# A new order of work within a pair of heads of a Mamba-2 mixer, and of load and scatter in its expert stage

## The diff under test

Four parts. (1) TensorE: the transposes of x move behind the second projection, the first two spreads stand between them, and the spreads 2 and 3 and the states move into the middle of the third projection. (2) ScalarE: the square and the copy of the gate are split and stand at different places, the taps, decays and evictions are interleaved anew; the first convolution's silu waits for the reads of pair j - 1 of the output's operands instead of its gate. (3) VectorE: the multiplication by the gate is a step of its own, for the second half after the first two scalings; the state steps go ahead of the product M. (4) GpSimd in the experts: the load of the down weights for slot i + 2 is issued ahead of the scatter of slot i.

```diff
--- before.py
+++ after.py
@@ -553,26 +553,27 @@
                         outputs(i - 2, 1)
                     if i == 1:
                         table_transposes()
-                    if j < 32:
-                        x_transposes(j, 0)
                     if i < 32:
                         proj(f"x{i}", 1)
                     if j < 32:
-                        x_transposes(j, 1)
+                        x_transposes(j, 0)
                         spread(j, 0)
                         spread(j, 1)
-                    if i < 32:
-                        proj(f"x{i}", 2, lambda: spread(j, 2))
+                        x_transposes(j, 1)
+
+                    def middle():
+                        spread(j, 2)
                         spread(j, 3)
                         states(j)
+
+                    if i < 32:
+                        proj(f"x{i}", 2, middle)
                         proj(f"x{i}", 3, lambda: spread(j, 4))
                         spread(j, 5)
                         proj(f"z{i}", 2)
                         proj(f"z{i}", 3)
                     elif i == 32:
-                        spread(j, 2)
-                        spread(j, 3)
-                        states(j)
+                        middle()
                         spread(j, 4)
                         spread(j, 5)
                 tensor.wait_ge(s_ac, 33)
@@ -643,7 +644,7 @@
                     scalar.wait_ge(s_cv, taps[(k, hf)] + 1)
                     j = int(k[1:]) if k[0] == "x" else 0
                     if j >= 2 and hf == 0:
-                        scalar.wait_ge(s_g, 2 * (j - 1))
+                        scalar.wait_ge(s_Ye, 2 * (j - 1))
                         scalar.wait_ge(s_t1, j - 1)
                     scalar.activation(conv_out(k, hf), acc_half(k, hf), AF.Silu).then_inc(s_sl, 1)
 
@@ -680,10 +681,12 @@
                         scalar.wait_ge(s_Y, 2 * j)
                     scalar.activation(stb[:, :, :], ST[:, :, :], AF.Copy).then_inc(s_stb, 1)
 
-                def gate_out(j):
+                def gate_square(j):
                     scalar.wait_ge(s_g, 2 * j + 2)
                     scalar.wait_ge(s_ac, j + 1)
                     scalar.activation(g2[:, :], gf[:, :], AF.Square).then_inc(s_sq, 1)
+
+                def gate_out(j):
                     if j >= 2:
                         scalar.wait_ge(d_gw[j % 2], 16 * (j // 2))
                     scalar.activation(gw[j % 2][:, :], gf[:, :], AF.Copy,
@@ -738,34 +741,39 @@
                     j = i - 1
                     if i < 32:
                         evict(f"x{i}", 0)
-                    if i >= 2:
-                        gate_out(i - 2)
-                    if i < 32:
                         evict(f"x{i}", 1)
-                        tap(f"x{i}", 0)
                     if j < 32:
                         decay(j, 0)
                         decay(j, 1)
                     if i < 32:
+                        tap(f"x{i}", 0)
+                    if j < 32:
+                        decay(j, 2)
+                    if i >= 2:
+                        gate_square(i - 2)
+                    if j < 32:
+                        decay(j, 3)
+                    if i < 32:
                         evict(f"x{i}", 2)
                     if j < 32:
-                        decay(j, 2)
-                        decay(j, 3)
                         decay_exp(j)
+                        decay(j, 4)
                     if i < 32:
                         evict(f"x{i}", 3)
                     if j < 32:
-                        decay(j, 4)
                         decay(j, 5)
                     if i < 32:
-                        conv_silu(f"x{i}", 0)
+                        tap(f"x{i}", 1)
                     if j < 32:
                         state_cast(j)
                     if i < 32:
-                        tap(f"x{i}", 1)
                         evict(f"z{i}", 2)
+                    if i >= 2:
+                        gate_out(i - 2)
+                    if i < 32:
+                        conv_silu(f"x{i}", 0)
+                        evict(f"z{i}", 3)
                         conv_silu(f"x{i}", 1)
-                        evict(f"z{i}", 3)
                 scalar.wait_ge(s_rv, 1)
                 scalar.activation(rq[:, :], rv[:, :], AF.Sqrt).then_inc(s_rs, 1)
             B.scalar(act)
@@ -845,11 +853,15 @@
                         pYd[:, :], op0=ALU.mult, op1=ALU.add).then_inc(s_Ye, 1)
                     vector.wait_ge(s_v.h, a)
                     vector.wait_ge(s_Ye, 2 * j + hf + 1)
-                    step(vector.tensor_add(t2[hf][:, :], t2[hf][:, :], tE[hf][:, :]))
+                    return s_v.up(vector.tensor_add(t2[hf][:, :], t2[hf][:, :], tE[hf][:, :]))
+
+                def gate(j, hf, m):
+                    vector.wait_ge(s_v.h, m)
                     if hf == 0 and j >= 1:
                         vector.wait_ge(s_gw, j)
                     vector.wait_ge(s_qe, NQ[(f"z{j}", 2 + hf)] + 1)
-                    vector.tensor_mul(gf[:, sl], t2[hf][:, :], sz[j % 2][:, sl]).then_inc(s_g, 1)
+                    vector.tensor_mul(gf[:, 512 * hf:512 * hf + 512], t2[hf][:, :],
+                                      sz[j % 2][:, 512 * hf:512 * hf + 512]).then_inc(s_g, 1)
 
                 vector.memset(raw[0][:, 0:3], 0.0)
                 vector.memset(raw[1][:, 0:3], 0.0)
@@ -909,8 +921,8 @@
                 for i in range(1, 34):
                     j = i - 1
                     if i >= 2:
-                        y_steps(i - 2, 0)
-                        y_steps(i - 2, 1)
+                        gate(i - 2, 0, y_steps(i - 2, 0))
+                        m = y_steps(i - 2, 1)
                     if j < 32:
                         vector.wait_ge(s_t0, j + 1)
                         if j >= 1:
@@ -918,17 +930,20 @@
                         scaled(xddp, pT[0], ddT[:, 0:8, :], j).then_inc(s_e0, 1)
                         vector.wait_ge(s_t1, j + 1)
                         scaled(xdd, pT[1], ddT[:, 8:16, :], j).then_inc(s_e1, 1)
+                    if i >= 2:
+                        gate(i - 2, 1, m)
+                    if j < 32:
                         if j >= 1:
                             vector.wait_ge(s_Y, 2 * j)
                         scaled(xdt, pT[1], dtT, j).then_inc(s_e1, 1)
                     if i < 32:
                         conv(f"x{i}", 0)
                     if j < 32:
+                        state_steps(j)
                         vector.wait_ge(s_E, j + 1)
                         vector.tensor_mul(M[:, :, :], M[:, :, :],
                                           _bc(CBT[:, :, :].rearrange("p c t -> p (c t)"), 1, 2)
                                           ).then_inc(s_M, 1)
-                        state_steps(j)
                     if i < 32:
                         conv(f"x{i}", 1)
                 vector.wait_ge(s_rp, 1)
@@ -1312,9 +1327,9 @@
                     if i + 2 < NT:
                         for j in range(3):
                             load_bank(i + 2, j)
-                    scatter(i)
                     if i + 2 < NT:
                         load_down(i + 2)
+                    scatter(i)
                 gpsimd.wait_ge(d_sc, 16 * NT)
             B.gpsimd(pool)
```

## What the kernel has to compute

```python
def mixer(hidden):                       # hidden = layernorm(x)
    z, xBC, dt = split(hidden @ in_proj_w.T)
    x, Bm, Cm = split(silu(causal_conv1d(xBC, conv_w, conv_b)))
    dt = softplus(dt + dt_bias)
    # by chunks, Acs = cumsum(dt * A):
    Yd = einsum(Cr, Br, exp(segsum(dt * A)), x * dt)          # inside a chunk
    states = einsum(Br, exp(Acs[-1:] - Acs), x * dt)
    state = state * exp(Acs[-1]) + states                     # from chunk to chunk
    Yo = einsum(Cr, state, exp(Acs))
    y = Yd + Yo + x * D
    y = y * silu(z)
    return (y * rsqrt(mean(y * y) + EPS) * norm_w) @ out_proj_w.T

def experts(x):                          # x = layernorm(x)
    scores = sigmoid(x @ router_w.T)
    combine = top 4 of (scores + e_bias), weights scores / their sum
    for e in range(16):
        g, u = split(x @ gate_up_proj[e].T)
        acc += combine[:, e] * (silu(g) * u @ down_proj[e].T)
    return acc + silu(x @ shared_gate_w.T) * (x @ shared_up_w.T) @ shared_down_w.T

x = x + mixer(layernorm(x))
x = x + experts(layernorm(x))
```

## Where the time went without the edit

| | |
|---|---|
| median of 3 runs | 2830.8 us (2827.83 to 2847.45) |
| profiled execution, its own time | 2850.52 us |
| its span, slowest core | 2847.9 us |
| spans of the 8 cores | 2780.2 to 2847.9 us |
| granted clock of the cores | 0.901 to 0.909 |
| busy: PE, DVE, ACT, POOL | 76%, 37%, 34%, 19% |
| chain that ended last: PE, DMA | 29%, 20% |
| of it the load of the down weights | 17% |
| idle of PE ahead of the down matmuls (L1409), put down to that load | 296.4 us |
| idle of PE ahead of the projection (L429), of it for the eviction of z | 18.7 us, 16.7 us |

### Profiler output for the unedited kernel

The page is one execution under the profiler, slowest core; times in us unless marked ns, Lnnn a source line. Parts: engine busy times, 40 slices in busy tenths (PEclk is TensorE's granted clock), DMA queues, the critical chain, the costliest instruction groups (busy, mean ns, idle before and its releaser), DMA issues.

```text
span 2847.9 us, 35583 instructions; the slowest of 8 cores (2780.2 to 2847.9 us)
## 1 busy us (share of the span) xinstructions
PE 2153.7 (76%) x11962; PEld 1027.1 (36%) x11962; DVE 1067.5 (37%) x1992; ACT 973.7 (34%) x1612; POOL 527.1 (19%) x557
## 2 busy tenths in 40 slices
PE   2778888888888887399957967495737593797795
PEld 1334444344344443144423433142313241343342
DVE  4567667667666666222325211021101020121121
ACT  2556666666675676200110111021101020121121
POOL 0102111211211211100001212131212131232230
PEclk9889999999999999599979988697878797898897
DMA  7799998788788785977758699969999979949857
GB/s 188 150 116 126 129 121 114 109 114 114 107 115 115 106 114 81 179 130 117 210 193 176 153 200 194 203 151 200 189 203 188 193 161 199 193 89 188 187 94 157
DMA packets 113599, 432.07 MB, mean 152 GB/s; under 512 B 32320, under 2 KB 49088, under 8 KB 94080
## 3 DMA queue, kind: packets, MB, share of 16 engines
q0 software_dynamic: 91136, 363.50, 75.3%
q1 hardware_dynamic: 22288, 66.30, 7.3%
HBM read 1016.36 MB, written 156.31 MB: 412 GB/s over the span
## 4 chain that ended last, share of the span: by engine, by line
PE 29%; DMA 20%; another core or an unknown queue 5%; issue 2%; DVE 1%; POOL 0%; SPq 0%; DVEq 0%; ACT 0%; POOLq 0%; ACTq 0%
DMA PD<-wdn,g_wrb 17%; PE pgu L1346 11%; PE pd L1409 9%; PE pm L1051 8%; DMA out<-yb,idxS 2%; DMA xl_scr<-xn 1%; PE ptf L1371 1%; DVE yb L1518 1%; PE ph L1357 0%; DMA ynb<-yn_scr 0%; POOL out L1286 0%; PE pt L1037 0%; DVE xg L1673 0%; DVE yb L1516 0%
## 5 line engine op out<-in xcount | busy, mean ns | idle before, releaser
L429 PE MATMUL pq<-xln,wt 128*128 128x512 bf16 x3184 | 734.9, 383 | 18.7 <-ACT sz L622 16.7
L1346 PE MATMUL pgu<-PG,xTm 128*128 128x512 bf16 x2256 | 543.0, 389 | 59.9 <-DMA PG<-wgb,g_wrb 40.2
L1409 PE MATMUL pd<-PD,hTm 128*128 128x512 bf16 x1320 | 336.5, 411 | 296.7 <-DMA PD<-wdn,g_wrb 296.4
L429 PEld LDWEIGHTS pq<-xln,wt 128*128 128x128 bf16 x3184 | 303.1, 99 | 380.2 <-issue 56.2
L1507 DVE COPY hTm<-ph 128x256 bf16<-128x256 bf16 x165 | 48.2, 292 | 754.8 <-PE ph L1357 754.6
L1346 PEld LDWEIGHTS pgu<-PG,xTm 128*128 128x128 bf16 x2256 | 216.8, 100 | 297.5 <-issue 85.2
L1409 PEld LDWEIGHTS pd<-PD,hTm 128*128 128x128 bf16 x1320 | 132.3, 104 | 451.5 <-issue 338.5
L808 DVE SCALAR_TENSOR_TENSOR acc<-raw,cw,acc 128x1024 f32<-128x1024 bf16 x192 | 246.5, 1284 | 122.2 <-ACT acc L638 108.5
L1490 ACT ACTIVATE yb<-pd,wsel 128x1024 f32<-128x1024 f32 x47 | 52.4, 1114 | 541.5 <-PE pd L1409 541.5
L381 POOL TENSOR_TENSOR accq<-accq,g 128x1024 f32<-128x1024 f32 x32 | 75.1, 2346 | 808.6 <-ACT g L686 808.6
L1286 POOL DMA_INDIRECT out<-yb,g_rt x47 | 75.5, 1606 | 765.0 <-DVE yb L1518 320.2
(11 more groups left out here) (217 smaller groups left out, 2457.2 us busy)
## 6 DMA issues: line engine op xcount, KB each, us to landing
wc<-wga POOLq DMA_DIRECT2D x128, 512.0 KB, 23.1
wt<-w1p POOLq DMA_DIRECT2D x66, 512.0 KB, 19.8
xf<-xin SPq DMA_DIRECT2D x16, 1024.0 KB, 5.5
wc<-wsx POOLq DMA_DIRECT2D x18, 512.0 KB, 50.2
yn_scr<-gw SPq DMA_DIRECT2D x32, 256.0 KB, 2.2
ynb<-yn_scr SPq DMA_DIRECT2D x4, 2048.0 KB, 23.0
g_xln2f<-w2t POOLq DMA_DIRECT2D x8, 1024.0 KB, 27.3
xres<-xin SPq DMA_DIRECT2D x32, 256.0 KB, 5.6
```

What stands on the lines that cost most here:

```text
L429: mm = tensor.matmul(pq[q % 2][0:m, 0:b - a], w[:, kc, 0:m], xln[:, kc, a:b], start=(kc == 0), stop=(kc == KC - 1))
L1346: mm = tensor.matmul(pgu[(3 * i + j) % 2][:, :], src[:, kc, :], PG[P][:, j, 512 * kc:512 * kc + 512], start=(kc == 0), stop=(kc == KC - 1))
L1409: mm = tensor.matmul(pd[db // 2][:, (db % 2) * 512:(db % 2) * 512 + 512], hT[i % 2][:, kc, :], PD[P][:, kc, db * 512:db * 512 + 512], star ...
```

## Timing with the edit

Run time went down by 5.6%.

The changed kernel takes 2672.94 us (median; before 2832.01 us beside it), a ratio of 0.9438 with a 95% interval of 0.9418 to 0.9458: 159 us less. The profiled execution spans 2665.2 us on its slowest core, core 0 (2847.9 before, also core 0), so that the two traces lie 183 us apart: the traced execution of before took 2850.52 us and is longer than the median. The granted clock is 0.905 to 0.913 over the cores (0.901 to 0.909 before). In some executions of either kernel the cores of one die show a lower granted clock and the time is some per cent longer; the ratios leave these out, and the times of ScalarE's order alone, of TensorE's order alone and of TensorE's order put back are each that of the one execution that is left.

The account below looks back on a forecast made before the run. The prediction took TensorE's waits on other engines to cost the pair loop 4.6 us a pair, and down weights to bound the expert stage. 2831 - 115 (pairs) - 15 (experts) gave about 2700 us, range 2655 to 2775.

Parts of the forecast that it names:

- TensorE's half projection: Pair loop: the first two spreads get half a projection more before the third needs their bank; relu wait 2.6 us a pair.
- The other two steps: Pair loop: ScalarE has no square, copy and tap ahead of the relus; second convolution, started before state cast, ends before outputs.
- The size of a pair: Pair loop: about 30.1 us before, TensorE without a wait at about 25.8; 3.8 us saved, over 31 pairs about 115.
- handshakes: Pair loop: an allowance of 0.5 us a pair, leaving 3.8 us saved a pair.
- the old three: TensorE's pair-loop waits for ScalarE's relu (2.6 us a pair), VectorE's read of pYd (1.5) and z's eviction (0.5).
- VectorE's work: Pair loop: VectorE, like ScalarE, was to stay near 20.3 us of work.
- The transfers still fit, but just: Pair loop: transfers, 0.77 of 30 us or 23 us a pair, were still to fit in the shorter pair.
- The experts: Expert stage, bound by down weights: their load may start 2 to 4 us earlier some 15 times; 15 us taken.
- full queues conserve work: Expert stage: traffic is full at 328 GB/s in the 5 us read, so the earlier load was credited only 15 us.
- the scatter's own transfer: Expert stage: with eviction and scatter issue, said to hold the down load back, 4.1 us from yb's start to the load's.
- The slower side: Scatters land behind 45.66 us loads, GpSimd issues later loads about 10 us late at 15 changes; 2870 us, slower 0.04.
- The other half: Second part of the slower case of 2870 us: the pair loop gains nothing because weights then come late.

## Looking back

### Why the prediction was right on the time, and where its steps missed

The prediction was 2700 us with a range of 2655 to 2775; measured were 2672.94. The direction, the place and the kind of the gain held: idle time of TensorE in the pair loop, ended by semaphores of other engines, went away. Step by step:

- **What carried it.** ScalarE's order in the pair loop is the main cause. With that order alone, TensorE, VectorE and the experts left as they were, the kernel took 2709.4 us in one execution, beside 2832.81 us of before: 123 us less, where the whole change saves 159, and the stretch from the first to the last output matmul fell from 950.3 to 826.7 us. Before, ScalarE did the squares and the copy of the gate, an eviction and a tap ahead of the relus that TensorE's third spread waits for (80.4 us over the loop), and tapped the second half of the convolution so late that VectorE came late to pYd (46.0 us). Which of the two moves is worth how much was not separated.
- **A step that failed: TensorE's half projection.** The prediction gave it first: the first two spreads get more room before the third needs their bank. With TensorE's order alone the kernel took 2959.78 us, 4% more than before, and the wait for the relu was 2.54 us as it had been. A pair took 32.55 us at full clock, since the states now stood ahead of the tile whose eviction ScalarE's old order put before the next relus, and 33.8 us in the mean, since the granted clock in the loop was 0.95 where it had been 0.99. With TensorE's order alone put back, the loop took 816.9 us, against 817.5 us with it in a kernel with the same two other orders on the same chip. That step bought nothing. The other two steps that it named, ScalarE's relus freed of the square, the copy and the tap, and the second convolution started before the state cast, are both ScalarE's order, and held.
- **The size of a pair.** Forecast were 3.8 us saved a pair and 115 us in all. The loop fell from 950.3 to 806.9 us, 143 us. I had taken 0.5 us a pair off for handshakes, 15 us in all; TensorE is busy 774.18 of 786 us there, so that hardly any of it was due. And I had put a pair of before at 30.1 us, where the loop's mean is 30.7 (950.3 over 31), which is 17 us more; the pair of after came out as followed, 25.7 us in most pairs beside 25.8, 26.0 in the mean. The waits that I had read come to 143.1 us over the whole loop. That the loop fell by just this is partly luck: 15 us of waits are left or new (6.6 for the old three, 8.2 for weights), and about as much, 14 us, came from TensorE's busy time, which the prediction did not have: the granted clock was 0.99 before and is 1.00.
- **VectorE's part.** With all three orders the loop took 806.4 us, with ScalarE's alone 826.7, on the same chip. VectorE's work did not stay near 20.3 us a pair as forecast: it was busy 668.68 of 786 us, some 22 us a pair, because one step of its convolution got 1.9 us longer; it had the room. What ScalarE's order leaves is a wait of 1.0 us a pair for the eviction of z, behind a state cast that waits 1.98 us for VectorE's state steps; doing these steps ahead of the product M takes it away. The trace of the kernel with ScalarE's order alone shows that wait; a run with VectorE's order alone was not made.
- **What was given back.** "The transfers still fit, but just" held: their share rose from 0.83 to 1.01 over the loop, and TensorE waited 8.2 us for weights. What I had not counted is the end of the loop: the wait ahead of the output projection's first matmul rose from 19.9 to 34.2 us, and of the 145 us by which the loop ends sooner, 135 are left at the first down matmul. Its weights and inputs are loaded in that stretch at a DMA share of about 1.0, so that full transfers are the likely reason; the trace names the end of the mixer's program as releaser and no transfer, and no run tested it.
- **The experts: right direction, wrong size.** Forecast were 15 us. The load first alone gave a ratio of 0.9909 (0.9876 to 0.9942), 26 us; in the changed kernel the stage is 24 to 64 us shorter on the eight cores. The 15 came from the argument that full queues conserve work. The work is nearly conserved: share times length is 0.85 x 1363 = 1159 us before and 0.87 x 1315 = 1144 after. But the queues are not full all along: the same shares leave idle time of the transfer engines worth 204 us before, and 171 after, and an earlier issue can eat into it. The shares are rounded to a hundredth, which is 7 us in each of these, so that they bear the sign of the argument and not its size. I had taken one full stretch of 5 us for the stage. And the scatter's own transfer, which the argument put ahead of the load, is not there in the trace: the 1.57 us between the scatter's instruction and the load are put down to issuing.
- **The slower side.** Its mechanism exists, and is smaller than priced: scatters land behind the loads, and GpSimd's waits for them rose from 297.0 to 578.9 us on core 0 with the load first alone, most of it in place of 320.2 us that it used to wait for the result's eviction. TensorE's waits for gate and up weights went from 60 to 106 us on core 0; those for the down weights fell from 296.4 to 196.7 and outweigh it. The other half, weights that come late in the pair loop, is the 8.2 us.

### What to carry to other kernels

When several engines run fixed programs tied by semaphores, look up who is late, not who waits: here TensorE waited, and moving TensorE's own work alone made the kernel 4% slower, while moving ScalarE's alone gave 123 us of a gain of 159. Sum the waits of the bounding engine over the whole loop, not over one pair, and expect most of that sum back, less what the next limit takes; here that was the transfers, whose share went from 0.83 to 1.01. Read the granted clock beside the waits: in the run that waited most it was also the lowest. Where queues look full, work out the idle part of the stretch before saying that order cannot help.

### What the runs showed of the hardware

One step of VectorE's convolution and GpSimd's addition of squares now meet, and both get longer. VectorE and GpSimd in the kernel before and in the changed one (start, us):

```profile
804.06 1.21 DVE L816 TENSOR_TENSOR xdd<-pT,ddT 128x1024 bf16<-128x1024 bf16 x1
804.42 2.35 POOL L381 TENSOR_TENSOR accq<-accq,g 128x1024 f32<-128x1024 f32 x1 [24.83 <-ACT g L686]
807.23 4.06 DVE L808 SCALAR_TENSOR_TENSOR acc<-raw,cw,acc 128x1024 f32<-128x1024 bf16 x3 [0.83 <-ACT acc L638]
```

```profile
714.45 5.96 DVE L816 SCALAR_TENSOR_TENSOR acc<-raw,cw,acc 128x1024 f32<-128x1024 bf16 x3
716.12 3.20 POOL L381 TENSOR_TENSOR accq<-accq,g 128x1024 f32<-128x1024 f32 x1 [20.82 <-PE pq L429]
```

The three steps took 4.06 us in the kernel before and take 5.96 here; the third takes 3189 ns, the two ahead of it 1275 and 1283. The addition took 2.35 us and takes 3.20. That is as if each in turn held something that the other needs: the addition waits 0.85 us for a step to end, then the third step waits about 1.9 us for the addition. The Trainium skill, page "SBUF — State Buffer", section "Who interferes with whom", says that VectorE and GpSimd share one pair of SBUF ports under an exclusive lock, and that a VectorE instruction with two inputs in SBUF contends with a GpSimd instruction that reads SBUF, while one with at most one input in SBUF does not (outside the modes that use both ports). The traces agree: the convolution step reads two tensors in SBUF and is stretched, and in the kernel before the same addition ran beside scalings that read one of theirs from PSUM, at 2.35 us and 1.21 us, neither of them longer. It costs VectorE 1.9 us a pair, off TensorE's path here: TensorE waits 3.7 us in all for VectorE's reads of pYd.

The clock did not fall with the load: TensorE went from 85% to 98% busy in the loop, at a granted clock of 0.99 before and 1.00 after. It was lower where TensorE waited more: with TensorE's order alone its waits in the loop came to some 202 us, where before had 151, and the clock from 300 to 1200 us was 0.95, with a stretch at 0.50 in nearly every pair. In the one read closely, the stretch, 702 to 706 us, began just behind idle times of 2.54 and 0.65 us, and 15 matmuls took 5.01 us in it instead of 3.40.
